# One ring of seven PSUM banks in the order of TensorE's writes, in place of two rings by reading engine

**Trace summary.** How to read it: one execution, slowest core, us unless ns; L and a number is a source line. 1 busy time by engine, 2 the same in 40 slices (tenths; PEclk the granted TensorE clock), 3 DMA queues, 4 the chain that set the end, 5 groups by cost and what they waited for, 6 DMA issues and landing times.

```text
span 544.6 us, 9510 instructions
## 1 busy us (share of the span) xinstructions
PE 491.0 (90%) x3190; PEld 281.9 (52%) x3190; DVE 401.6 (74%) x1209; ACT 312.4 (57%) x586; POOL 200.6 (37%) x268
## 2 busy tenths in 40 slices
PE   7788989988799889989999999998989898898784
PEld 3443444434354345556565666564856474554643
DVE  6789998799489977975786687775676854464475
ACT  1586785767667785666756546544465433654230
POOL 5522663365236642664346514521041100510100
PEclk9999999989999999999999999999999998999988
DMA  6455533114223634548345652632303200000000
GB/s 147 132 159 182 159 114 118 45 47 143 82 85 123 172 68 107 107 123 156 117 105 110 125 136 86 135 58 58 59 21 61 58 2 2 20 2 0 2 13 26
DMA packets 29673, 47.17 MB, mean 87 GB/s; under 512 B 4649, under 2 KB 15145, under 8 KB 29113
## 3 DMA queue, kind: packets, MB, share of 16 engines
q1 hardware_dynamic: 28496, 45.72, 32.5%
q10 hardware_dynamic: 1128, 0.85, 0.7%
HBM read 27.22 MB, written 18.87 MB: 85 GB/s over the span
## 4 chain that ended last, share of the span: by engine, by line
PE 58%; DVE 15%; ACT 14%; issue 5%; POOL 4%; DMA 2%; SPq 1%; ACTq 1%; DVEq 0%; POOLq 0%
PE ps L659 14%; PE ps L616 11%; PE ps L729 10%; PE ps L576 5%; DVE ps L1273 4%; ACT PG L895 4%; PE ps L610 4%; PE ps L862 3%; PE ps L574 2%; ACT xn L1034 2%; PE ps L780 2%; PE ps L710 2%; PE ps L601 1%; ACT QS L970 1%; DMA rope_sb<-in_rope 1%
## 5 line engine op out<-in xcount | busy, mean ns | idle before, releaser
L895 ACT ACTIVATE PG<-ps 128x512 f32<-128x512 f32 x320 | 178.5, 600 | 127.6 <-PE ps L616 81.9
L1273 DVE CUSTOM_DVE_ANT_0 ps<-ps,below 128x512 f32<-128x512 f32 (+1 forms) x256 | 156.1, 638 | 40.9 <-PE ps L576 21.8
L616 PE MATMUL ps<-QS,K 128*128 128x512 f32 x320 | 115.8, 446 | 4.8 <-ACT PG L895 3.1
L659 PE MATMUL ps<-PG,V 128*32 128x512 f32 (+3 forms) x1024 | 97.1, 452 | 12.2 <-DVE ON L1320 5.1
L616 PEld LDWEIGHTS ps<-QS,K 128*128 128x128 f32 x320 | 54.0, 190 | 47.7 <-ACT PG L895 21.4
L1263 DVE TENSOR_REDUCE NM<-ps 128x2 f32<-128x512 f32 (+1 forms) x96 | 63.3, 685 | 16.3 <-PE ps L601 16.1
L576 PE MATMUL ps<-K,QS 96*128 96x256 f32 (+3 forms) x256 | 71.4, 336 | 1.1 <-DVEq L1589 0.9
L610 PE MATMUL ps<-QS,KS 128*128 128x128 bf16 (+3 forms) x256 | 62.0, 303 | 5.6 <-ACT PG L895 3.0
L574 PE MATMUL ps<-KS,QS 96*128 96x256 bf16 (+3 forms) x256 | 63.3, 300 | 0.5 <-DVE terms L1379 0.4
L1108 POOL TENSOR_TENSOR rstd<-ve,half 128x4 f32<-128x4 f32 x20 | 20.3, 1017 | 111.8 <-DVE ve L1255 77.9
L1216 POOL TENSOR_SCALAR_AFFINE_SELECT PG<-PG 128x512 f32<-128x512 f32 x64 | 39.7, 643 | 50.0 <-ACT PG L895 49.6
(11 more groups left out here) (170 smaller groups left out, 676.5 us busy)
## 6 DMA issues: line engine op xcount, KB each, us to landing
scr<-QC SPq DMA_DIRECT2D x24, 512.0 KB, 2.8
QS<-scr SPq DMA_DIRECT2D x64, 128.0 KB
scr<-room SPq DMA_DIRECT2D x20, 256.0 KB, 2.6
QS<-scr SPq DMA_DIRECT2D x15, 288.0 KB
KS<-scr SPq DMA_DIRECT2D x15, 288.0 KB
QS<-scr SPq DMA_DIRECT2D x64, 64.0 KB
x<-in_x SPq DMA_DIRECT2D x4, 256.0 KB, 3.3
out_x<-x SPq DMA_DIRECT2D x3, 256.0 KB, 2.3
```

Of the source, the lines that this page charges most:

```text
L616: mm = pe.matmul(bank.rearrange("p (h q) -> p h q", h=HG), keys[:, SEQ[n] % 2, P * j:P * j + P], QS2[:, heads, P * i:P * i + P], start=(ke ...
L659: mm = pe.matmul(out, v, p, start=(j == 0), stop=(j == NT - 1), skip_group_check=True)
L895: act.activation(PG[:, n % 2, unit_place(LAYER[n], (u + k) % UNITS), :], ps[:, BANK_OF["unit", u + k], :], ACT.Exp, scale=scale).then_inc( ...
L1273: dve.tensor_tensor_reduce(out=bank[:, 0:w], in0=bank[:, 0:w], in1=below[:, T - w:T], scale=-1.0, scalar=-NEG, op0=ALU.add, op1=ALU.min, a ...
```

**Starting point.**

| | before |
|---|---|
| median of 3 runs | 545.0 us (544.27 to 546.27) |
| profiled execution: its time, its span | 546.34 us, 544.6 us |
| TensorE (PE) busy | 491.0 us, 90% |
| weight loads (PEld) busy | 281.9 us, 52% |
| VectorE (DVE) busy | 401.6 us, 74% |
| ScalarE (ACT) busy | 312.4 us, 57% |
| GpSimd (POOL) busy | 200.6 us, 37% |
| granted TensorE clock, mean | 0.983 |

**Task.**

```python
# layer 1: 16 heads of 8 channels; layer 2: 16 heads of 64, keys and values from a latent of 16
scores = jnp.einsum('bhqd,bhkd->bhqk', q, k) * scale
scores = jnp.where(causal, scores, jnp.finfo(scores.dtype).min)
attn = jax.nn.softmax(scores, axis=-1)
out = jnp.einsum('bhqk,bhkd->bhqd', attn, v)
...
routed = jnp.einsum('ne,nec->nc', comb, _experts(xf, Wg, Wu, Wd))   # 8 experts, 2 chosen, after layer 2
return (shared + routed).reshape(b, t, c)
```

**Patch.** The banks of units, fills and most side products came from two rings: banks 0, 6, 1, 7 for what VectorE empties and banks 2, 3, 4 for what ScalarE empties. Now one ring of all seven, 0, 2, 6, 3, 1, 4, 7, is dealt out in the order in which TensorE writes. The fixed banks of the first ten side products and of the last ones stay. Instructions and their order are the same; the banks, and with them the item that each write waits for, differ.

```diff
 PRE_BANKS, LAST_BANKS = (6, 7, 0, 1, 2, 3, 4, 6, 7, 1), (6, 7, 0, 1, 2, 3)
-DVE_RING, ACT_RING = (0, 6, 1, 7), (2, 3, 4)
-
-
-READ_BY_ACT = ("turnmax", "x1T", "v1", "o1T", "o1y", "x2T", "latv", "o2T", "x3T")
+RING = (0, 2, 6, 3, 1, 4, 7)
...
                 if 0 <= n < NG and i < 2 + hh % 2:
-                    yield "unit", n * UNITS + 5 * (hh // 2) + 2 * (hh % 2) + i, True
+                    yield "unit", n * UNITS + 5 * (hh // 2) + 2 * (hh % 2) + i
                 if -2 <= n < NG - 2 and i < fills_of(hh)[1]:
-                    yield "fill", (n + 2) * FILLS + fills_of(hh)[0] + i, False
+                    yield "fill", (n + 2) * FILLS + fills_of(hh)[0] + i
...
                 if stage == "y3part" and part == 0:
-                    yield "side", BANK0["y3", b, 0], False
+                    yield "side", BANK0["y3", b, 0]
                 elif stage != "y3" or b < B - 2:
                     takes = "ropeA2" if stage == "ropeA" and part % 2 else stage
                     for k in range(TAKES.get(takes, (0,))[0]):
-                        yield "side", BANK0[stage, b, part] + k, stage in READ_BY_ACT
+                        yield "side", BANK0[stage, b, part] + k
...
-_rings, _last = [0, 0], {}
-for _kind, _u, _act in written():
+_items, _last = 0, {}
+for _kind, _u in written():
...
     else:
-        _ring = ACT_RING if _act else DVE_RING
-        _bank = _ring[_rings[_act] % len(_ring)]
-        _rings[_act] += 1
+        _bank = RING[_items % len(RING)]
+        _items += 1
     BANK_OF[_kind, _u], HOLDER[_kind, _u], _last[_bank] = _bank, _last.get(_bank), (_kind, _u)
```

**Forecast.** TensorE was taken to bound layer 2, and a bank wait to cost time only where it leaves TensorE idle. The sum was 545.0 - 4.5 (ScalarE's room) + 1 (VectorE's lost write) = 541.5 us, range 534 to 549.

**Outcome.** The edit cost 0.97% of the run time.

The changed kernel takes 550.3 us (median of 4, 548.8 to 552.0) beside 544.9 us for the kernel before: a ratio of 1.0097, 95% interval 1.0061 to 1.0132, or 5.4 us slower.

A forecast was written before the change was run, and what follows sets the result against it.

The forecast's parts named there:

- The term of -4.5 us: Score units: one more write of room for ScalarE removes about 6 us of 11.0 us exponential waits, 4.5 us kept.
- The term of +1 us for VectorE's lost write: Fills of the maxima: VectorE loses about one write of room, adding about 1 us, as its waits were near zero.
- That TensorE bounds layer 2: Layer 2, from 265 us: TensorE busy 34.69 of 35 us, ScalarE 23.23 and VectorE 26.68.
- The case it named for a slower kernel: VectorE's long-held side products block score units, 0.3 us in each of 32 groups, about 555 us; slower by over 0.5%: 0.21.

**Why the prediction was wrong.**

It forecast 541.5 us in place of 545.0 us: 4.5 us gained by score units, which ScalarE reads, less 1 us lost by fills, which VectorE reads. Measured were 550.3 us, outside its range of 534 to 549 us, and slower where it said faster.

**Main cause of the loss, for which the sum had no term.** One ring makes almost every write wait for the item seven writes earlier, whichever engine reads it. Once, ahead of group 0, that item is the v1 side product (the projection to the values) of sequence 1, whose reader ScalarE is busy zeroing for 7.29 us. TensorE waited 3.85 us for it at the ninth fill of group 0, and ScalarE's first copy of the values out of PSUM came 5.6 us later (61.3 against 55.7 us). With two rings up to the first score unit and one ring after it the kernel took 544.9 us (ratio 0.9994); with one ring up to there and two after it 550.5 us (1.0084); with one ring throughout, but that single product in a bank of its own, 544.9 us (0.9999).

**How 3.85 us of wait became 5.6.** VectorE read the ninth fill 3.2 us later than before. That pushed its four short steps on the maxima from 35.6 to 36.4 us, when GpSimd was idle, into GpSimd's work, which ended at 41.90 us; two casts of 0.17 us took 0.59 and 1.09 us and ended 0.03 us after GpSimd's instructions. The first read of group 1 was 5.8 us late. TensorE's granted clock also fell to the lower of its two levels (1.2 GHz) within the wait, averaging 0.65 from 36 to 44 us. With filler matmuls in the wait it stayed at 1.00 and, less the late start of that execution, the last read of group 0 ended 1.3 us earlier; yet the steps ended only with GpSimd's work again, 0.2 us earlier, and nothing was won (552.2 us).

**The term of -4.5 us failed: more room for ScalarE.** The prediction took the average distance between a score unit and the item it waits for (six writes before, seven after) and let it shorten 11.0 us of waits for exponentials by over half. They sum to 10.8 us after. The average does not hold where TensorE idles. The last quarter of a group writes unit, fill, unit, fill, unit, fill, fill: three units in seven writes. There three ScalarE items back and seven writes back are one and the same item, unless side products stand in between. Of the eleven such waits over 0.3 us before, ten name the same exponential after; unit 0 of group 13, for one, waits for unit 7 of group 12, with 0.88 us of idle time in each. Only the eleventh, in group 26, went as forecast: the unit went ahead, and the fill behind it waited less for the same exponential. Before, then after:

```profile
406.41 0.73 PE L616 MATMUL ps<-QS,K 128*128 128x512 f32 x2 [1.56 <-ACT PG L895]
```

```profile
411.11 0.44 PE L572 MATMUL ps<-K,QS 96*128 96x384 f32 x1 [1.10 <-ACT PG L891]
```

This is the 0.4 us gained around group 26. It stands in all five profiled executions with one ring there, and not with one ring up to the first score unit and two after it. So of 4.5 us the room for score units gave about 0.4.

The sum also left out three waits for side products that ScalarE reads, 2.7 us before, which show as signals of its queue:

```profile
PE ps L610 <- ACTq L926: 1.0, 1, 1.0
...
PE ps L616 <- ACTq L980: 0.9, 1, 0.9
PE ps L616 <- ACTq L1030: 0.8, 1, 0.8
```

They are gone after, but the copies of the values kept at most 0.1 us of that: the time went into other waits.

**The term of +1 us for VectorE's lost write** is neither shown nor refuted. With two rings up to the first score unit and one ring after it, waits for VectorE's reads of the maxima appeared that were not there before, 1.6 us in all. The time was the same (0.9994, 0.9965 to 1.0023, or -1.9 to +1.3 us), which leaves room for +1 us, but not for the forecast sum of -3.5 us.

**That TensorE bounds layer 2 was right where it was looked at**: 34.69 of 35 us busy from 265 us, before and after.

**The case it named for a slower kernel was right in kind and wrong in place.** It named side products that are held long, blocking other items, but looked at VectorE's chains, score units and 0.3 us in each of 32 groups (555 us). The block came once, from a reader on ScalarE, against a fill, in the prologue. The steady stretches alone had been looked at; the chain of waits of the kernel before already carried the zeroing at 9.7% of its first 75 us, and the copy of v1 right behind it.

**What to carry to other kernels.**

A shared round robin ties every writer to the slowest reader in it, so look for the one item whose reader is late, above all where engines still do setup work; here a bank of its own for that item was enough. Compare two rings by the item that each wait names at the places where the engine idles, not by average distances: here ten of eleven named the same item. And a delay may cost more than its length when it moves short work of one engine into the busy time of another.

**What the runs showed of the hardware.**

Short VectorE steps of 16 columns took 0.17 us with GpSimd idle and, ahead of group 1, up to 1.09 us while GpSimd ran its elementwise instructions of 512 columns, and each long one ended within 0.04 us of the end of a GpSimd instruction (five of five, in two kernels). The same holds over the whole of the two profiled executions of before and after: all 69 such steps that took over 0.3 us ended 0.02 to 0.04 us after a GpSimd instruction. Steps that began in the gap of 0.18 us between two such instructions stayed at 0.17 us (at 40.63 us in the changed kernel, at 42.19 us with fillers). The Trainium skill, Advanced Engine Details and Errata, VectorE Performance Modes, says that VectorE's second SBUF port is shared with GpSimd and that the two engines' instructions block each other there when VectorE uses both ports; the traces agree in the times, though they do not show the port.

TensorE's granted clock was 1.00 until the wait of 3.85 us, fell to 0.50 inside it and averaged 0.65 from 36 to 44 us; with fillers in the wait it was 1.00 there. The drops that show as 0.83 over 10 us also came with idle time: in the execution of before TensorE idled 1.3 us up to 116.6 us and 1.9 us up to 454.6 us, in that of after 1.5 us up to 246.2 us, and each time the clock was 0.50 for the matmuls right behind it. The same idle time does not always bring it: behind a wait of 1.5 us up to 241.9 us in the execution of before, the counterpart of the one at 246.2 us, the clock stayed at 1.00. Such drops stand at other places in the next execution, move a single execution by 0.5 to 1.5 us and can hide or feign a change of that size when two profiles are compared.
